# Graph attention over packed edge slots: batches of eight slots that span node tiles, in place of steps of two within a tile

## The diff under test

The slots of all tiles are packed one behind the other in one row of 1608, at most one slot for each edge of a tile's node of highest degree, and taken eight at a time whatever tile they belong to (201 batches). A table says for each slot which tile it is of and, where a tile begins, which one has just ended. Each tile's sum stays in a PSUM bank over its slots; ScalarE copies a bank and a maximum to `acc` and `runmax` after every slot (to a dummy place unless a tile has ended). Running maxima over a batch come from two scans, with limits that restart them where a tile begins. Six slots of a batch are weighed by one VectorE operation, two by ScalarE in 16 operations. Queries are loaded once for each tile. The ones beside each value head are dropped, so that a gathered row has 512 words, not 520. Two blocks, `keep_round` and `merge_round`, save and merge `acc` around a round; with the first round they handle one tile only. The core of the diff:

```diff
-G = 2
-U = 8
-STEPS = C // G + (E // P + (TILES - 1) * (G - 1)) // G
+B = 8
+RING = 3
+ACT_SLOTS = 2
+NS = -(-(C + E // P + 1) // B) * B
+BATCHES = NS // B
...
         with nc.Fori(0, (gmax + (C - 1)) // C) as r:
+            some = ((r + 8191) >> 13) * (ACCS - 1) + 1
+            keep_round(nc, sem, some, kept, ones, acc, runmax)
             one_round(...)
+            merge_round(nc, sem, some, kept, acc, runmax)
...
# vector
+                def prod(kk, b, c):
+                    j = (b % RING) * B + c
+                    tile = bounded(dve, tile_r[c % 2], TILES)
+                    dve.wait_ge(kv_in[j], turn(kk, b) * 16 + 16)
+                    dve.wait_ge(q_in, tile * 16 + 16)
+                    dve.tensor_tensor(kv[:, j, 0:D], kv[:, j, 0:D], q[:, bass.ds((tile & (QT - 1)) * D, D)],
                                       ALU.mult).then_inc(prod_made, 1)
...
+                    dve.tensor_reduce(slots_of(b), kv[:, r0:r0 + B, 0:D].rearrange("p c (h d) -> p c h d", d=HD),
                                       AX.X, ALU.add).then_inc(scored, 1)
...
+                    dve.tensor_tensor_scan(prefix[:, :], lims[:, b % 2, 0:SW], s[:, b % 2, :], 0.0, ALU.min, ALU.max).then_inc(prefixed, 1)
+                    dve.tensor_tensor_scan(segmax[:, b % RING, ::-1], lims[:, b % 2, :][:, :0:-1], prefix[:, ::-1], 0.0,
+                                           ALU.min, ALU.max).then_inc(topped, 1)
...
+                def weigh(kk, b):
+                    dve.wait_ge(exp_made, batch(kk, b) + 1)
+                    m = B - ACT_SLOTS
+                    dve.tensor_tensor(pv[:, b % 2, 1:m + 1, :]..., kv[:, r0:r0 + m, D:KVW]..., weights_at(b % 2, 1, m + 1)...,
+                                      ALU.mult).then_inc(weighed, 1)
+                def rescale(kk, b):
+                    v = dve.value_load(tab[0:1, bass.ds(at_slot(kk, b, -1), 1)], min_val=0, max_val=ACCS * P - 1)
+                    dve.wait_ge(summed, at_slot(kk, b, 0))
+                    dve.tensor_tensor(a, a, weights_at(b % 2, 0, 1)..., ALU.mult).then_inc(rescaled, 1)   # a: the open bank
+                def score_batch(kk, b, cs):
+                    for c in cs:
+                        prod(kk, b, c)
+                        look_up(kk, b, c + 2)        # a register load from the table
+                def body(kk, b, first=False, last=False):
+                    score_batch(kk, b + 1, range(B // 2))
+                    weigh(kk, b)
+                    rescale(kk, b)
+                    old_maximum(kk, b + 1)
+                    score_batch(kk, b + 1, range(B // 2, B))
+                    scores(kk, b + 1)
+                    maxima(kk, b + 1)
+                    differences(kk, b + 1)
...
# gpsimd
+                def gather(kk, b, first=False):
+                    pool.wait_ge(idx_ready, batch(kk, b) + 1)
                     if not first:
+                        pool.wait_ge(weighed, freed)
+                        pool.wait_ge(act_weighed, freed)
                         pool.reg_add(freed, freed, 1)
+                    for c in range(B):
+                        pool.indirect_dma_start(out=kv[:, j, :], in_=kv_rows, ...).then_inc(kv_in[j], 16)
...
# scalar
+                        act.activation(picks[:, bass.ds(to, C)], cols[:, t, :], ACT.Copy).then_inc(packed, 1)   # 98 tiles
...
+                def flush(kk, b, c):
+                    v = act.value_load(tab[0:1, bass.ds(at_slot(kk, b, c), 1)], min_val=0, max_val=ACCS * P - 1)
+                    act.wait_ge(summed, at_slot(kk, b, c))
+                    after(act, flushed, at_slot(kk, b, c) - 1)
+                    if c == B:
+                        act.wait_ge(rescaled, batch(kk, b) + 1)
+                    act.activation(acc[:, bass.ds(to * VW, VW)], sum_ps[:, bass.ds(bank * BANK, VW)], ACT.Copy)
+                    act.activation(runmax[:, bass.ds(to * HEADS, HEADS)], segmax...[:, :, c], ACT.Copy).then_inc(flushed, 1)
+                def body(kk, b, ahead=True, last=False):
+                    indices(kk, b + 2 * RING)
+                    for c in range(1, 6):
+                        flush(kk, b, c)
+                    weights(kk, b + 1)
+                    flush(kk, b, 6)
+                    weigh_heads(kk, b + 1, range(0, units // 2))
+                    flush(kk, b, 7)
+                    weigh_heads(kk, b + 1, range(units // 2, units)).then_inc(act_weighed, 1)
+                    flush(kk, b, 8)
+                    limits(kk, b + 3)
...
# tensor
+                def total(kk, b):
+                    pe.wait_ge(rescaled, batch(kk, b))
+                    pe.wait_ge(weighed, batch(kk, b) + 1)
+                    for c in range(B):
+                        if c >= B - ACT_SLOTS:
+                            pe.wait_ge(act_weighed, batch(kk, b) + 1)
+                        v = pe.value_load(tab[0:1, bass.ds(at_slot(kk, b, c), 1)], min_val=0, max_val=ACCS * P - 1)
+                        after(pe, flushed, at_slot(kk, b, c - 5))
+                        blank(bounded(pe, (v + 1) & 7, 7))          # zeroes the next bank, a bf16 matmul
+                        pe.matmul(sum_ps[:, ...bank of v...], ident[:, :], pv[:, b % 2, c + 1, :],
+                                  start=False, stop=False, skip_group_check=True).then_inc(summed, 1)
```

More of the change, by code:

```diff
@@ L20 @@
 VW = HEADS * (HD + 1)
-KVW = D + VW
+KVW = 2 * D
+KVS = 520
 PW = 3 * D
@@ L44 @@
 TAB = TILES + 1
-U = 8
-V = G - 1
-BEFORE_STORE = 6
+ACCS = TAB + 1
 B = 8
-STEPS = C // G + (E // P + (TILES - 1) * (G - 1)) // G
-LOOPS = (STEPS - 2) // B
-assert B % 2 == 0 and B % U == 0
+RING = 3
+ACT_SLOTS = 2
+QT = 4
+BANK = 512
+NS = -(-(C + E // P + 1) // B) * B
+BATCHES = NS // B
+LOOPS = BATCHES // (2 * RING)
+PIECE = NS // 4
+SW = HEADS * (B + 1)
+OUTSIDE = 1 << ROW_SHIFT
 NEG = -3.0e30
@@ L625, in bounded, with after @@
     return eng.snap(value).with_bounds(min_val=0, max_val=most)
+def after(eng, signal, value):
+    if not isinstance(value, int) or value > 0:
+        eng.wait_ge(signal, value)
 def gnn_kernel(nc, x_rows, xT, src, dst, wT, bias, woT, out):
@@ new lines, in keep_round, with _ @@
+def keep_round(nc, new_sem, some, kept, ones, acc, runmax):
+    used = [new_sem("kept_out"), new_sem("kept_clear")]
+    kept_out, kept_clear = used
+    with nc.Block() as block:
+        @block.sync
+        def _(sp):
+            with sp.Fori(0, some) as i:
+                tile = bounded(sp, i, ACCS - 1)
+                sp.dma_start(kept[bass.ds(tile * P, P), 0:VW], acc[:, bass.ds(tile * VW, VW)]).then_inc(kept_out, 16)
+                sp.dma_start(kept[bass.ds(tile * P, P), VW:], runmax[:, bass.ds(tile * HEADS, HEADS)]).then_inc(kept_out, 16)
+                sp.wait_ge(kept_out, i * 32 + 32)
+        @block.vector
+        def _(dve):
+            with dve.Fori(0, some) as i:
+                tile = bounded(dve, i, ACCS - 1)
+                dve.wait_ge(kept_out, i * 32 + 32)
+                dve.tensor_scalar(acc[:, bass.ds(tile * VW, VW)], ones[:, 0:1].to_broadcast([P, VW]), 0.0, None, ALU.mult)
+                dve.tensor_scalar(runmax[:, bass.ds(tile * HEADS, HEADS)], ones[:, 0:HEADS], M0, None, ALU.mult).then_inc(kept_clear, 1)
+                dve.wait_ge(kept_clear, i + 1)
+    cleared(nc, used)
@@ new lines, in merge_round, with _ @@
+def merge_round(nc, new_sem, some, kept, acc, runmax):
+    used = [new_sem(x) for x in ("back_in", "back_free", "back_top", "back_diff", "back_exp", "back_scaled")]
+    back_in, back_free, back_top, back_diff, back_exp, back_scaled = used
+    with ExitStack() as ps:
+        st = ps.enter_context(nc.sbuf_tensor("st", [P, VW + HEADS], F32))
+        top = ps.enter_context(nc.sbuf_tensor("top", [P, HEADS], F32))
+        diff = ps.enter_context(nc.sbuf_tensor("diff", [P, 2 * HEADS], F32))
+        with nc.Block() as block:
+            @block.sync
+            def _(sp):
+                with sp.Fori(0, some) as i:
+                    tile = bounded(sp, i, ACCS - 1)
+                    sp.wait_ge(back_free, i + 1)
+                    sp.dma_start(st[:, :], kept[bass.ds(tile * P, P), :]).then_inc(back_in, 16)
+            @block.vector
+            def _(dve):
+                dve.memset(top[:, :], 0.0).then_inc(back_free, 1)
+                with dve.Fori(0, some) as i:
+                    tile = bounded(dve, i, ACCS - 1)
+                    m, a = runmax[:, bass.ds(tile * HEADS, HEADS)], acc[:, bass.ds(tile * VW, VW)]
+                    dve.wait_ge(back_in, i * 16 + 16)
+                    dve.wait_ge(back_free, i + 1)
+                    dve.tensor_tensor(top[:, :], m, st[:, VW:], ALU.max).then_inc(back_top, 1)
+                    dve.wait_ge(back_top, i * 2 + 1)
+                    dve.tensor_tensor(diff[:, 0:HEADS], st[:, VW:], top[:, :], ALU.subtract).then_inc(back_diff, 1)
+                    dve.tensor_tensor(diff[:, HEADS:], m, top[:, :], ALU.subtract).then_inc(back_diff, 1)
+                    dve.wait_ge(back_diff, i * 2 + 2)
```

(176 more changed lines are left out.)

377 lines of the change are left out of this document (150 added, 227 removed).

## The program it belongs to

```python
q = (h @ Wq.T + bq).reshape(N, HEAD_DIM, HEADS) * scaling
k = (h @ Wk.T + bk).reshape(N, HEAD_DIM, HEADS)
v = (h @ Wv.T + bv).reshape(N, HEAD_DIM, HEADS)
s = jnp.einsum('edh,edh->eh', q[row], k[col])       # row: source node of an edge, col: its neighbour
m = jax.ops.segment_max(s, row, num_segments=N)
e = jnp.exp(s - m[row])
z = jax.ops.segment_sum(e, row, num_segments=N)
attn = e / z[row]
out = jax.ops.segment_sum(attn[:, None, :] * v[col], row, num_segments=N)
x = _layernorm(x + out.reshape(N, -1) @ Wo.T + bo)
```

## Where the time went without the edit

| | before |
|---|---|
| median of 3 runs | 3676.54 us |
| profiled execution, its own time | 3651.06 us |
| its span | 3649.2 us |
| VectorE busy | 2997.1 us (82%) |
| TensorE busy | 2404.8 us (66%) |
| GpSimd busy | 2359.5 us (65%) |
| ScalarE busy | 2290.9 us (63%) |
| moved by the DMA engines | 699.01 MB |

### One profiled run, no edit

The page is one execution under the profiler, slowest core; times in us unless marked ns, Lnnn a source line. Parts: engine busy times, 40 slices in busy tenths (PEclk is TensorE's granted clock), DMA queues, the critical chain, the costliest instruction groups (busy, mean ns, idle before and its releaser), DMA issues. The chain is left out here.

```text
span 3649.2 us, 81094 instructions
## 1 busy us (share of the span) xinstructions
PE 2404.8 (66%) x8615; PEld 1288.1 (35%) x8615; DVE 2997.1 (82%) x9476; ACT 2290.9 (63%) x9987; POOL 2359.5 (65%) x2269
## 2 busy tenths in 40 slices
PE   2887786630005777777777777777777777777787
PEld 2776543320002333333333333333333333333354
DVE  8877887982116998898899899899999999987687
ACT  0111022210006888888888888888898888987766
POOL 3334200757677777777777777777777777777455
PEclk9998897765558999999999999999999999998799
DMA  1221172576316888888888888888888888888844
GB/s 37 71 70 60 50 129 87 151 255 182 103 16 191 242 244 240 238 247 238 239 244 244 238 248 244 236 249 246 244 250 244 249 247 249 251 237 210 161 145 136
DMA packets 384358, 699.01 MB, mean 192 GB/s; under 512 B 67526, under 2 KB 253030, under 8 KB 384152
## 3 DMA queue, kind: packets, MB, share of 16 engines
q0 software_dynamic: 153088, 492.76, 48.3%
q1 hardware_dynamic: 218506, 204.47, 17.8%
q10 hardware_dynamic: 12702, 1.10, 0.8%
HBM read 619.59 MB, written 78.70 MB: 191 GB/s over the span
## 5 line engine op out<-in xcount | busy, mean ns | idle before, releaser
L945 POOL DMA_INDIRECT kv<-kv_rows,idx x1698 | 1793.2, 1056 | 551.2 <-issue 377.6
L997 ACT ACTIVATE pv<-kv,s 128x33 f32<-128x33 f32 x6792 | 1621.9, 310 | 56.5 <-ACT s L991 35.6
L1059 PE MATMUL sum_ps<-pv,ident 128*128 128x264 f32 x1698 | 620.7, 448 | 660.5 <-DVE pv L847 659.5
L807 DVE TENSOR_TENSOR prod<-kv,q 128x512 f32<-128x512 f32 x849 | 587.1, 691 | 172.8 <-DMA kv<-kv_rows,idx 162.6
L1063 PE MATMUL sum_ps<-pv,ident 128*128 128x264 f32 x1698 | 594.7, 433 | 72.8 <-DVE pv L855 64.2
L1061 PE MATMUL sum_ps<-pv,ident 128*128 128x264 f32 x1698 | 608.1, 440 | 37.8 <-ACT pv L997 19.3
L1059 PEld LDWEIGHTS sum_ps<-pv,ident 128*128 128x128 f32 x1698 | 258.9, 192 | 1020.6 <-DVE pv L847 1020.6
L814 DVE TENSOR_REDUCE s<-prod 128x16 f32<-128x512 f32 x849 | 576.3, 679 | 8.5 <-issue 0.3
L1063 PEld LDWEIGHTS sum_ps<-pv,ident 128*128 128x128 f32 x1698 | 273.0, 193 | 322.6 <-DVE pv L855 306.2
L1061 PEld LDWEIGHTS sum_ps<-pv,ident 128*128 128x128 f32 x1698 | 265.9, 192 | 342.4 <-ACT pv L997 333.7
L847 DVE TENSOR_TENSOR pv<-kv,s 128x264 f32<-128x264 f32 x849 | 367.0, 432 | 1.9
(11 more groups left out here) (167 smaller groups left out, 2765.1 us busy)
## 6 DMA issues: line engine op xcount, KB each, us to landing
q<-q_perm SPq DMA_DIRECT2D x849, 128.0 KB
kv<-kv_rows,idx POOLq DMA_INDIRECT x1698
kv_rows<-kv_st SPq DMA_DIRECT2D x98, 260.0 KB, 3.7
xt_sb<-in_xT SPq DMA_DIRECT2D x98, 128.0 KB, 3.3
node_rows<-q_st SPq DMA_DIRECT2D x98, 128.0 KB, 3.6
x_perm<-hots SPq DMA_DIRECT2D x1, 12544.0 KB, 40.1
q_perm<-kv_st SPq DMA_DIRECT2D x98, 128.0 KB, 1.9
x<-x_perm SPq DMA_DIRECT2D x98, 128.0 KB, 2.0
```

Source lines behind the costliest of these rows:

```text
L807: dve.tensor_tensor(prod[:, :, :], kv[:, j, :, 0:D], q[:, j, :].unsqueeze(1).to_broadcast([P, G, D]), ALU.mult).then_inc(prod_made, 1)
L945: pool.indirect_dma_start(out=kv[:, j, g, :], out_offset=None, in_=kv_rows, in_offset=bass.IndirectOffsetOnAxis(ap=idx[:, j, g:g + 1], axi ...
L997: last = act.activation(pv[:, b, V * VW + at_h:V * VW + at_h + HD + 1], kv[:, j, V, D + at_h:D + at_h + HD + 1], ACT.Copy, scale=s[:, b, V ...
L1059: pe.matmul(sum_ps[b][:, 0:VW], ident[:, :], pv[:, b, g * VW:(g + 1) * VW], start=g == 0, stop=False)
```

## Measured

Change in run time: +19.6%.

| | before | after |
|---|---|---|
| median | 3680.84 us (4 runs) | 4396.01 us (4 runs, 4395.28 to 4398.82) |
| profiled execution, its span | 3649.2 us | 4393.5 us |
| first product to last product of the walk | 1117.6 to 3461.1 us | 1132.6 to 4183.6 us |
| VectorE / TensorE / GpSimd / ScalarE busy | 2997.1 / 2404.8 / 2359.5 / 2290.9 us | 2692.8 / 3134.7 / 2195.9 / 1806.8 us |
| moved by the DMA engines | 699.01 MB | 574.03 MB |

The ratio is 1.196 (95% interval 1.189 to 1.202): slower by a fifth, where a gain of 3% was forecast. Of the 744 us between the spans, 15 lie before the walk, 707 in it and 22 behind it.

What follows compares the result with a forecast made beforehand. GpSimd's gathers were taken to bound the walk: 201 batches at 10.7 us make 2151 us, 150 us off, about 25 us given back, so 3676 falls to about 3555; predicted 3560 us, 8 in 10 between 3460 and 3740.

Steps and rivals of the forecast that it cites:

- Fewer gathers, and their pace as the floor: GpSimd in the walk: gathers fall from 1698 to 1608; at 1.30 us each, floor 2090 us, 10.4 us a batch.
- VectorE's sum of 8.8 us for a batch: VectorE in the walk: eight products, reduce, weighing, PSUM rescale and five small operations take some 8.8 us, so barely fit.
- Eight register loads and the hand-overs, priced at 0.3 us over the gathers' floor: VectorE and ScalarE each load eight registers and hand over twice a batch; batch put at 10.7 us against 10.4.
- The prediction's own counter-case: VectorE's register loads outlast products: 11.8 us a batch, walk 2370 us, kernel about 3770 us; chance of slower 0.23.
- ScalarE's sum of 9.1 us for a batch: ScalarE in the walk: 16 weighings, eight flushes with a small copy, three small operations take some 9.1 us, barely fitting.
- 25 us given back around the walk: Packing copies behind the last run and the two blocks that keep and merge a round cost about 25 us.

Runs made afterwards that it cites:

- run 206: Not a run's number: 206 counts gathers. "That run" is the changed kernel with products from a fixed tile and TensorE cut to two small bf16 matmuls a slot: 3611.1 us.

## Afterwards

### Why the prediction was wrong

The main cause of the slowdown is that the change made VectorE load and compute a register for every slot, in the stream that also issues its vector instructions. The product of a slot takes 0.43 us, and the next one starts 1.19 us after it. The idle time before products is 975 us over the walk. About 130 us of it are returns of the loop; the other 845 us, 4.2 us for each of the 201 batches of eight slots, go with the registers, for with products that use no register 12 us were left. A batch took 15.3 us, where its gathers need 10.4. Close behind VectorE stood TensorE, at half its clock, with 14.0 us for a batch, so that taking the register work of the products away alone gave back only 246 us.

- **Fewer gathers, and their pace as the floor: the count was right, the floor was out of reach.** A gather still takes 1.01 us and 0.30 us of issue, but GpSimd stood idle for 474 of 1000 us, 333 of them waiting for indices and free buffers that VectorE and ScalarE release.
- **VectorE's sum of 8.8 us for a batch: right as work, wrong as time.** The means measured add up to 3.4 us for eight products, 2.29 for the reduce, 1.76 for the weighing, 0.43 for the rescale and 1.30 for five small operations: 9.2 us. But the sum took a product's duration, 0.36 to 0.42 us, for the time from one product to the next, which was 1.19 us. The kernel before did not show the difference: it had one register load for two slots, behind a product of 0.69 us and a reduce of 0.68 us, and VectorE's issue time there was 23 us in 1000. With products that read a fixed tile and no register, they follow each other at 0.36 us (four in 1.42 us).
- **Eight register loads and the hand-overs, priced at 0.3 us over the gathers' floor: the step that failed.** The batch came out 4.9 us over that floor. In each batch VectorE was busy for 8.9 us and idle for 6.4, about 4.2 of them for the registers of the products. A load is 303 ns, its range arithmetic another 250 ns, and masks, address and waits bring the stream to 1.19 us a slot. The prediction's own counter-case, that the register load behind each product takes longer than the product and cannot hide, is what happened, but it was put at 11.8 us a batch, 3.5 us short.
- **ScalarE's sum of 9.1 us for a batch** was on the safe side: it was busy for 7.7 us, and stood waiting for TensorE's sums for 404 of 1000 us.
- **TensorE had no term at all.** It makes one float32 and one bf16 matmul for a slot, 1.51 us at the clock it was granted, and the hand-over to and from VectorE's rescale between batches takes 1.9 us. Taking VectorE's register work for products away alone brought 4396 down only to 4150 us, because TensorE then set 14.0 us. Making TensorE light alone gave 4285 us, and VectorE's rescale, which that edit also spared register work, accounts for about all of the 111 us (0.56 us a batch). Both together gave 3611 us, about the time of the kernel before (3648 us beside it).
- **The granted clock was taken for granted.** It was 1.00 in the walk before and 0.50 throughout the walk after, with TensorE 79% busy. The Trainium skill (TensorE: Matmul & The Clock Gate, Part 1) says that the array runs at half rate by default and that activity releases it. The traces agree on the two levels; on the release they agree only in part, since with zero matmuls of 32 rows added TensorE was 90% busy and the clock stayed at 0.50, while with a float32 matmul of 128 rows added it was 87% busy and the clock averaged 0.84. Which property of the added matmul did it was not tried. That the half clock costs time in the kernel after as it stands is not shown: VectorE waited 1.1 us for TensorE in the whole walk.
- **The loop's return was not seen.** VectorE stood still for about 4 us once in six batches, 0.65 us a batch, about 130 us in all; its branch and the first instruction behind it lie 3.7 us apart. Over the whole execution the instruction queue moved 4.28 MB, against 0.34 MB before the change. The Trainium skill (Runtime: NRT & Kernel Launch, Instruction fetch mechanics) says that a taken branch whose target is outside the pages an engine holds stalls until they are fetched; the trace agrees, with the 4.06 us and that queue, but no run here shortened the loop body, so this part is read and not tested.
- **25 us given back around the walk** were 37 us (15 ahead of it, 22 behind it). About 17 of the 22 are the last batch on its way from its last product to its last sum, 23 us where the kernel before needed 6.

### What to carry to other kernels

Count what goes through an engine's instruction stream, not only what its datapath does: here a register load with its address arithmetic left 0.76 us of idle time behind each instruction of 0.43 us. An index that a small operation needs is better looked up once for many of them, or fixed when the kernel is built. Give every engine a term in the sum, the ones that have slack before the change too, and take the second longest as the bound on what mending the first can bring: here 4396 fell to 4150 and 4285 us one at a time, and to 3611 us together. A change that thins TensorE's work may lose its clock as well, as here from 1.00 to 0.50; look at the granted clock before reusing a matmul's old duration.

### What the runs showed of the hardware that had not been expected

With VectorE's products free of registers and TensorE light, the gathers averaged 1.112 us in place of 1.008. Most of the long ones begin during VectorE's 1536-wide weighing, as in this stretch of that run's timeline:

```profile
2509.67 1.00 POOL L1044 DMA_INDIRECT kv<-kv_rows,idx  x1 [0.30 <-issue]
2510.05 1.75 DVE L976 TENSOR_TENSOR pv<-kv,pv 128x1536 f32<-128x1536 f32 x1
...
2510.97 1.69 POOL L1044 DMA_INDIRECT kv<-kv_rows,idx  x1 [0.30 <-issue]
```

The gather that begins during the weighing takes 1.69 us, the one ahead of it 1.00 us. In the whole of that run 206 gathers begin during a weighing, and 200 of them take over 1.2 us; each of the 200 ends 0.87 to 0.88 us after the weighing does, however early in it the gather began. The 1248 gathers that meet no weighing average 1.02 us. At a full 1.41 us of pitch the gathers' floor is 11.3 us a batch, not 10.4. The constant distance speaks for a gather that is held up until the weighing ends, but no run took the weighing away. The Trainium skill (SBUF — State Buffer, Who interferes with whom) says that a VectorE instruction with two inputs in SBUF contends with a GpSimd instruction that reads SBUF, over a port pair that one of them locks. That would fit these rows, with the 0.87 us; whether a gather counts as such a reader, no run here shows.
